# Attention's last steps with four score banks and an earlier, split projection; the last adapter in two halves of 256 tokens

## The chip, the core and the metric

The kernel runs on one core of a Trainium2 chip, in one launch. The metric is the device time in microseconds, the median of three runs. A core has five engines with instruction streams of their own, which meet only at semaphores: TensorE (PE in the profile; its weight loads are PEld), VectorE (DVE), ScalarE (ACT), GpSimd (POOL) and SyncE (SP), which here issues all DMAs.

## The reference

x is (2, 1024, 256): 2048 tokens of 256 features, with a conditioning vector of 64 numbers for each of the two batches. Four layers follow one another.

```
L0: x = x + alpha_a * attention(ada_rmsnorm(x))      16 heads of 16; softmax(q k' / 4) v; output matrix W_o
    x = x + alpha_f * ((silu(h gate') * (h hidden')) out' + out_b),  h = ada_rmsnorm(x), 1024 hidden
L1: x = (layernorm(x) * w + b + tanh(lin(cond))) * w + b
L2: u = (x * s * rsqrt(mean x^2)) up';  val, gate = split(u);  h = val * gelu(gate)
    x = x + quant8(h) ternary(down)'                 h quantized per token to int8, down to -1, 0, 1
L3: x = x + relu(x Wd_b' + bd) Wu_b' + bu            adapter; Wd_b, Wu_b generated per batch from cond
```

The result is x. Everything is computed in fp32 or as sums of split products.

## The kernel before

x lies transposed in SBUF as `x_t`, features on the partitions and the 2048 tokens along them, in four chunks of 512 tokens (`CH`, chunks 0 to 3, called c). Batch 0 is chunks 0 and 1. Matmuls that need fp32 accuracy are made of three fp32r products, high times high, low times high and high times low (`three`, lines 350 to 352); each operand therefore needs a high part (a rounding copy) and a low part (value minus high part).

**Attention** runs over 16 units (a quad of four heads times half of its batch's queries) of eight key tiles: 128 steps g with four score tiles m = 4g to 4g+3. A score (line 1724) is a matmul of 128 keys by 512 queries into one of three PSUM banks (0, 1, 2, by m modulo 3). ScalarE exponentiates each to `probs` (line 1087). `values(g)` (line 1740) multiplies the four probabilities of step g with v into bank 3. The row maxima that the softmax subtracts come from a second set of score tiles (line 1679), two rows a step, in the bank pairs 4-5 and 6-7, reduced by VectorE (line 1355). TensorE's program is: `values(g)`, then the maxima of that step between the scores 4g+7 to 4g+10 (`beside`). A score waits for the exponential of the score three before it. Where no maxima are left (from g = 117), `hold_row` (line 1749) puts four unused matmuls a step in their places.

In the last of these steps the work of chunk 0 begins, tied to steps by `EARLY_AFTER`: `N1` normalizes the attention output (VectorE), `N2` makes its high part (ScalarE, line 1128, after score 476), `N3` its low part (VectorE, line 1411), `W` is the output projection (TensorE, 12 matmuls after step 120), `W1` adds it to x (VectorE, line 1421), `W2` squares (ScalarE, line 1109, after score 488), `W3` sums (VectorE, line 1387), `S` is the statistic's matmul (line 1823, after step 122), `S1` the root (ScalarE, line 1148, with a table load before and after it), `S2` the reciprocal, `S3` the scaling, `S4` the high part and the full value of the normed input (ScalarE, lines 1158 and 1162, two halves each, after score 504), `S5` its low part (VectorE). On GpSimd, `make_ternary` (lines 901, 904, 907) prepares the ternary weights meanwhile; it starts when VectorE has the mean of `down`.

**The token-wise layers** then run in an order written by `schedule()`: a list of steps that every engine walks through, doing its own part of each. `G` are gate and hidden matmuls, `H` the high and low parts of their product, `O` the output matmul, `E`, `E1` its way back to x; `M`, `V`, `R` are the statistics of the layer norm and the rms norm; `U` the up-projection by token tiles t of 128, `Q` the quantization (VectorE, lines 1502 to 1519), `Q1` its rounding copy (ScalarE, line 1202), `T` transposes (TensorE), with their copy (ScalarE, line 1209), `D` the ternary matmul (line 1882) and its scaling (ScalarE, line 1216), `Z` transposes back (line 1890) and adds to x (VectorE, line 1526). The adapter of a chunk is `X1` (high part of x, ScalarE, line 1131), `X2` (low part, GpSimd, line 1015; for chunk 3 VectorE, line 1416), `L` (down matmuls, six of 512 columns), `L1` (Relu, ScalarE, line 1223), `L2` (the same unrounded and its low part, VectorE, lines 1531 and 1535), `Y` (up matmuls, six), `Y1` (sum to `osb`, VectorE, line 1542, and its store, SP). All results of W, S, M, V, R, T, D, Z, L and Y use banks 6 and 7 in turn, each waiting until the one two before has been read (`take_misc`). The list ends, behind the last `U`, with: Z(3,0), D(3,1), Q(3,3), X2(2), L(2), L1, L2, T(3,2), Q1(3,3), Z(3,1), D(3,2), Y(2), Y1(2), T(3,3), Z(3,2), D(3,3), Z(3,3), X1(3), X2(3), L(3), L1, L2, Y(3), Y1(3), where (3,1) is chunk 3, tile 1.

## Time and profile before

| | us |
|---|---|
| median of 3 runs (lowest to highest) | 796.02 (792.11 to 798.87) |
| the profiled execution, and its span | 793.85, 792.1 |
| PE busy (share of the span) | 729.1 (92%) |
| PEld busy | 422.2 (53%) |
| DVE busy | 562.0 (71%) |
| ACT busy | 502.3 (63%) |
| POOL busy | 146.7 (19%) |

A busy share is the time in which at least one instruction of the engine was under way. Attention ends at 453.82 us of the span, the last up-projection at 764.22; the rows below give times from the span's start. In a timeline row stand start, length, engine, line, operation, output and inputs with their shapes, the number of instructions merged, and in brackets the idle time of the engine before it and what ended that. A row of the windows view gives, for a stretch, the busy time and the instructions (x) of each engine, and at its end the granted TensorE clock as a share of full speed, the share of DMA and the GB/s.

### The profile page before, as it was taken

The numbers are of one execution on the slowest core, as the hardware profiler recorded it, in microseconds if no ns is written. First come the engines' busy times: TensorE is split into PE (matmuls) and PEld (weight loads), VectorE is DVE, ScalarE is ACT, GpSimd is POOL, SyncE is SP. The second block draws the span as 40 slices with busy tenths as digits, with TensorE's granted clock in tenths as the row PEclk, the third lists the DMA queues.
The fourth block names the chain that finished last, engine by engine and source line by source line (L and its number), as shares of the span: only waits on it lengthen the run. The fifth ranks groups of instructions, "written<-read, shape, count | busy, mean of one in ns | idle before, by whom it ended". The sixth has DMA issues, their size and how long they took to land.

```text
span 792.1 us, 11062 instructions
## 1 busy us (share of the span) xinstructions
PE 729.1 (92%) x3918; PEld 422.2 (53%) x3918; DVE 562.0 (71%) x653; ACT 502.3 (63%) x850; POOL 146.7 (19%) x135
## 2 busy tenths in 40 slices
PE   7797999999999999999999798999997898898984
PEld 5655334434344444444434276777775675676762
DVE  4486688888988888889981337466578667879673
ACT  4553678778777877777776735355555655456551
POOL 4266102020111100000057148202020011001010
PEclk9999899999999999999999899999998999899996
DMA  5799592634628362420133013100000000000001
GB/s 166 173 288 257 191 294 85 119 98 142 138 82 214 99 143 56 135 49 12 29 108 75 28 47 106 46 10 0 1 1 0 1 0 5 23 1 0 27 1 53
DMA packets 43013, 65.40 MB, mean 83 GB/s; under 512 B 22632, under 2 KB 24936, under 8 KB 39336
## 3 DMA queue, kind: packets, MB, share of 16 engines
q1 hardware_dynamic: 42960, 64.71, 29.9%
q8 instruction: 31, 0.51, 0.3%
q14 instruction: 22, 0.18, 0.1%
HBM read 44.83 MB, written 19.53 MB: 81 GB/s over the span
## 4 chain that ended last, share of the span: by engine, by line
PE 72%; DVE 11%; ACT 6%; issue 4%; DMA 3%; POOL 2%; SPq 2%; ACTq 0%; DVEq 0%; POOLq 0%
PE ps L1724 18%; PE ps L1740 15%; PE ps L350 9%; PE ps L352 8%; PE ps L351 8%; PE ps L1679 7%; DVE neg_max L1355 2%; PE ps L1702 2%; DVE std L1432 2%; PE ps L1823 1%; DMA q_st<-max_parts 1%; PE ps L1882 1%; DVE amax L1502 1%; DVE ht L1516 1%; SPq L580 1%
## 5 line engine op out<-in xcount | busy, mean ns | idle before, releaser
L1355 DVE TENSOR_REDUCE neg_max<-ps 128x1 f32<-128x1024 f32 x256 | 301.0, 1219 | 63.8 <-PE ps L1679 63.5
L1087 ACT ACTIVATE probs<-ps 128x512 f32<-128x512 f32 x512 | 264.8, 605 | 72.0 <-PE ps L1724 72.0
L1724 PE MATMUL ps<-q_st,k_st 50*128 50x512 f32 x384 | 146.5, 457 | 7.4 <-ACT probs L1087 5.8
L1740 PE MATMUL ps<-probs,v_aug 128*17 128x512 f32 x1024 | 138.5, 613 | 0.7 <-ACT probs L1087 0.7
L1724 PEld LDWEIGHTS ps<-q_st,k_st 50*128 50x128 f32 x384 | 65.3, 187 | 119.7 <-ACT probs L1087 106.6
L1679 PE MATMUL ps<-k_st,q_st 48*128 48x512 f32 x384 | 117.7, 445 | 3.2 <-DMA k_st<-d_im 2.8
L1679 PEld LDWEIGHTS ps<-k_st,q_st 48*128 48x128 f32 x384 | 53.4, 188 | 16.9 <-DVE neg_max L1355 5.9
L350 PE MATMUL ps<-up_hi,n_hi 128*128 128x512 f32 x128 | 56.3, 440 | 4.2 <-DVE ht L1492 4.1
L350 PE MATMUL ps<-n_hi,ffn_hi 128*128 128x512 f32 x128 | 55.7, 435 | 0.8 <-issue 0.8
L1470 DVE TENSOR_TENSOR gf<-act_sb,ps 128x512 f32<-128x512 f32 x32 | 21.9, 684 | 47.0 <-ACT act_sb L1174 46.8
L1432 DVE RECIPROCAL std<-std 128x512 f32<-128x512 f32 x12 | 40.2, 3351 | 17.3 <-ACT std L1148 17.3
L352 PE MATMUL ps<-up_lo,n_hi 128*128 128x512 f32 x128 | 51.8, 405 | 0.0
L351 PE MATMUL ps<-up_hi,n_lo 128*128 128x512 f32 x128 | 51.8, 404 | 0.0
L351 PE MATMUL ps<-n_hi,ffn_lo 128*128 128x512 f32 x128 | 51.6, 403 | 0.0
L352 PE MATMUL ps<-n_lo,ffn_hi 128*128 128x512 f32 x128 | 51.4, 401 | 0.0
L1724 PE MATMUL ps<-q_spare,k_spare 50*128 50x512 f32 x128 | 47.9, 447 | 0.0
L1174 ACT ACTIVATE act_sb<-ps 128x512 f32<-128x512 f32 x32 | 19.0, 595 | 38.3 <-PE ps L352 38.2
L1679 PE MATMUL ps<-k_spare,q_spare 48*128 48x512 f32 x128 | 41.5, 438 | 0.4 <-DVE neg_max L1355 0.3
L1492 DVE TENSOR_TENSOR ht<-act_sb,ps 128x512 f32<-128x512 f32 x32 | 21.8, 683 | 26.8 <-ACT act_sb L1195 26.6
L1724 PEld LDWEIGHTS ps<-q_spare,k_spare 50*128 50x128 f32 x128 | 21.6, 184 | 35.2 <-ACT probs L1087 33.1
L1195 ACT ACTIVATE act_sb<-ps 128x512 f32<-128x512 f32 x32 | 19.0, 594 | 33.2 <-PE ps L352 32.3
L870 POOL CAST ffn_hi<-unit_raw 128x768 fp32r<-128x768 f32 x8 | 6.6, 824 | 164.9 <-DMA unit_raw<-in_ffn 164.9
(193 smaller groups left out, 1166.8 us busy)
## 6 DMA issues: line engine op xcount, KB each, us to landing
hyp_w<-in_hyp SPq DMA_DIRECT2D x16, 1024.0 KB, 6.9
d_im<-qk_sb SPq DMA_DIRECT2D x24, 256.0 KB, 6.1
k_st<-d_im SPq DMA_DIRECT2D x12, 384.0 KB, 8.4
q_st<-d_im SPq DMA_DIRECT2D x10, 384.0 KB, 5.8
d_im<-qk_sb SPq DMA_DIRECT2D x24, 128.0 KB, 2.8
d_im<-qk_more SPq DMA_DIRECT2D x12, 256.0 KB, 3.7
unit_raw<-in_ffn SPq DMA_DIRECT2D x8, 384.0 KB, 4.3
x_t<-in_x SPq DMA_DIRECT2D x4, 512.0 KB, 5.6
```

Source lines behind the costliest of these rows:

```text
L350: nc.tensor.matmul(dst, w_hi, x_hi, start=start and i == 0, stop=False)
L351: nc.tensor.matmul(dst, w_lo, x_hi, start=False, stop=False)
L352: last = nc.tensor.matmul(dst, w_hi, x_lo, start=False, stop=stop and i == n - 1)
L1087: nc.scalar.activation(probs[:, score_slot(m)], ps[:, ST_BANK + m % 3, :], ACT.Exp, scale=SCALE).then_inc(exp_done, 1)
L1174: nc.scalar.activation(dst, src, ACT.Silu).then_inc(silu_done, 1)
L1355: nc.vector.tensor_reduce(neg_max[:, u % 2, col:col + 1], ps[:, bank:bank + 2, :].rearrange("p h x -> p (h x)"), axis=AX.X, op=ALU.max, ne ...
L1432: nc.vector.reciprocal(std[:], std[:]).then_inc(rstd_done, 1)
L1470: nc.vector.tensor_tensor(gf[:, n % 2], act_sb[:, u], ps[:, 2 * u + 1, :], ALU.mult).then_inc(gf_done, 1)
L1492: nc.vector.tensor_tensor(ht[:, t % 2, cs(jj)], act_sb[:, u], ps[:, 2 * u, :], ALU.mult).then_inc(ht_done, 1)
L1679: last = nc.tensor.matmul(ps[:, max_bank(n) + half, :], q_st[slot][to, at:at + P], k_st[slot][to, (2 * half + p) * CH:(2 * half + p + 1) * ...
L1724: nc.tensor.matmul(ps[:, ST_BANK + m % 3, :], k_st[slot][to, key:key + P], q_st[slot][to, at:at + CH], start=True, stop=True).then_inc(st_ ...
L1740: last = nc.tensor.matmul(ps[32 * j:32 * j + HD + 1, AV_BANK, :], v_aug[:, quad // NQ * KT + kt, quad % NQ * JH + j, :], probs[:, score_sl ...
```

## The change

- Attention has a fourth score bank from score 471 on: bank 4, the first of the last maxima's, joins 0, 1 and 2. A score waits for the last exponential that read its bank, now the one four before. The order of scores and values on TensorE is the same. `hold_row` writes bank 5, twice a step instead of four times.
- Chunk 0's projection is made in two parts, the first output half after step 119, the second after step 120. The mean of `down` is taken one step earlier.
- `N2`, `W2` and the full value of `S4` move for chunk 0 from ScalarE to VectorE. `S4` follows score 508 instead of 504; `S1` keeps its place behind 496.
- Small results use banks 4 and 5 beside 6 and 7 as soon as the last feed-forward output has been read.
- `L` is ordered so that the four products with the high part come first and the wait for the low part stands behind them, in every chunk.
- The last chunk's adapter is done in two parts of 256 tokens, each with its own high part, low part, matmuls and two stores.
- The end of the list is written out anew (`last_steps`): T(3,3) stands ahead of Y(2), and Z(3,2) behind D(3,3).

```
+LAST_PARTS = 2
...
+    return out[:out.index(("U", NCH - 1, tiles - 1, 1)) + 1] + last_steps()
+
+
+def last_steps():
+
+    p, c = NCH - 2, NCH - 1
+    return [("Z", c, 0), ("D", c, 1), ("Q", c, 3), ("X2", p, 0), ("L", p, 0), ("L1", p, 0),
+            ("L2", p, 0), ("T", c, 2), ("Q1", c, 3), ("Z", c, 1), ("D", c, 2), ("T", c, 3),
+            ("Y", p, 0), ("Y1", p, 0), ("X1", c, 0), ("X2", c, 0), ("D", c, 3), ("Z", c, 2),
+            ("Z", c, 3), ("X1", c, 1), ("X2", c, 1), ("L", c, 0), ("L1", c, 0), ("L2", c, 0),
+            ("L", c, 1), ("L1", c, 1), ("L2", c, 1), ("Y", c, 0), ("Y1", c, 0), ("Y", c, 1),
+            ("Y1", c, 1)]
...
+        ROWLESS = max(g for g in range(STEPS) if plan[g + 1])
+        FOUR = JH * (ROWLESS + 2) - 1
...
+        def score_bank(m):
+
+            if m < FOUR:
+                return ST_BANK + m % 3
+            return (MAX_BANK, *(ST_BANK + (FOUR + i) % 3 for i in range(3)))[(m - FOUR) % 4]
...
-        TAIL = STEPS - KT
-
-        EARLY_AFTER = {TAIL - 2: [("N2", 0)], TAIL: [("W", 0)], TAIL + 1: [("W2", 0)],
-                       TAIL + 2: [("S", 0)], TAIL + 3: [("S1", 0)], TAIL + 5: [("S4", 0)]}
+        EARLY_PE = {ROWLESS + 3: ("W", 0, 0), ROWLESS + 4: ("W", 0, 1), ROWLESS + 6: ("S", 0)}
+        EARLY_ACT = {ROWLESS + 7: ("S1", 0), ROWLESS + 10: ("S4", 0)}
...
+        out_read = steps.index(("E1", NCH - 1))
+        misc_banks, misc_freed, used = [], [], {6: -2, 7: -1}
+        for n, (st, _, free) in enumerate(misc):
+            if 4 not in used and steps.index(st) > out_read:
+                used[4], used[5] = -2, -1
+            bank = min(used, key=used.get)
+            last = used[bank]
+            misc_banks.append(bank)
+            misc_freed.append(misc[last][2] if last >= 0 else
+                              (y_out, 2 * NCH) if bank < 6 else None)
+            used[bank] = n
...
+                    elif kind == "N2" and not c:
+                        dve.wait_ge(onorm_done, 1)
+                        nc.vector.tensor_copy(o4_hi[:], o_c[:]).then_inc(o4_hi_done, 1)
...
+                    elif kind == "W2" and not c:
+                        dve.wait_ge(x1_done, KD)
+                        dve.wait_ge(gen_step, 20)
+                        nc.vector.tensor_tensor(sq[:], xc, xc, ALU.mult).then_inc(sq_done, 1)
...
-                    if m >= 3:
-                        pe.wait_ge(exp_done, m - 2)
+                    if m == FOUR:
+                        pe.wait_ge(max_done, UROWS * UNITS)
+                    elif m >= 3:
+                        pe.wait_ge(exp_done, bank_before(m) + 1)
...
-                        elif hold and scores_now:
-                            hold_row(place // 2, place % 2)
+                        elif hold and scores_now and place < 2:
+                            hold_row()
...
-                        for f in range(KD):
+                        for f in st[2:] or range(KD):
...
-                        pe.wait_ge(o4_hi_done, o4_n["X1", c] + 1)
-                        pe.wait_ge(o4_lo_done, o4_n["X1", c] + 1)
-                        three(pe, dst, [(wd_hi[:, b, k], wd_lo[:, b, k], o4_hi[:, k], o4_lo[:, k])
-                                        for k in range(KD)]).then_inc(l1_ready, 1)
+                        to = part_cols(st)
+                        pe.wait_ge(o4_hi_done, o4_n[("X1", c, st[2])] + 1)
+                        for k in range(KD):
+                            nc.tensor.matmul(dst[:, to], wd_hi[:, b, k], o4_hi[:, k, to],
+                                             start=k == 0, stop=False)
+                            nc.tensor.matmul(dst[:, to], wd_lo[:, b, k], o4_hi[:, k, to],
+                                             start=False, stop=False)
+                        pe.wait_ge(o4_lo_done, o4_n[("X1", c, st[2])] + 1)
```

## Rows read from the trace of the kernel before

**Rows 1.** Windows view (start:end, length, busy by engine, clock, DMA):

```profile
410.58:453.82 43.24, 36.67 (x191) 13.50 (x191) 13.49 (x14) 31.09 (x55) 20.79 (x10) 0.90 0.18 47
...
764.22:792.10 27.88, 14.55 (x73) 9.54 (x71) 12.54 (x22) 8.09 (x11) 0.00 (x0) 0.78 0.10 38
```

**Rows 2.** Timeline (start, length, engine line, operation, idle) of TensorE, attention's end:

```profile
413.48 1.05 PE L1740 MATMUL ps<-probs,v_aug 128*17 128x512 f32 x8
...
415.71 0.49 PE L1724 MATMUL ps<-q_st,k_st 50*128 50x512 f32 x1
416.13 1.05 PE L1740 MATMUL ps<-probs,v_aug 128*17 128x512 f32 x8
...
427.63 1.05 PE L1740 MATMUL ps<-probs,v_aug 128*17 128x512 f32 x8
...
431.59 1.91 PE L1740 MATMUL ps<-probs,v_aug 128*17 128x512 f32 x8
...
436.45 1.05 PE L1740 MATMUL ps<-probs,v_aug 128*17 128x512 f32 x8
...
443.41 1.05 PE L1740 MATMUL ps<-probs,v_aug 128*17 128x512 f32 x8
...
451.16 1.91 PE L1740 MATMUL ps<-probs,v_aug 128*17 128x512 f32 x8 [0.75 <-ACT probs L1087]
453.82 0.77 PE L350 MATMUL ps<-n_hi,ffn_hi 128*128 128x512 f32 x1 [0.75 <-issue]
```

**Rows 3.** Timeline of ScalarE, same stretch:

```profile
415.06 1.09 ACT L1087 ACTIVATE probs<-ps 128x512 f32<-128x512 f32 x2 [0.58 <-PE ps L1724]
...
428.58 1.06 ACT L1109 ACTIVATE sq<-x_t 128x1024 f32<-128x1024 f32 x1 [3.91 <-DVE x_t L1421]
...
443.31 0.81 ACT L1158 ACTIVATE n_hi<-xn,cv 128x512 fp32r<-128x512 f32 x1
...
446.13 3.01 ACT L1087 ACTIVATE probs<-ps 128x512 f32<-128x512 f32 x6
```

**Rows 4.** Timeline of VectorE, same stretch and one operation later:

```profile
420.71 1.22 DVE L1411 TENSOR_TENSOR o_lo<-o_c,o_hi 128x1024 fp32r<-128x1024 f32 x1
...
429.67 0.69 DVE L1387 TENSOR_TENSOR sqs<-sq 128x512 f32<-128x512 f32 x1 [1.18 <-ACT sq L1109]
...
484.05 2.31 DVE L1394 TENSOR_TENSOR xn<-x_t,std 128x1024 f32<-128x1024 f32 x1
```

**Rows 5.** Timeline of GpSimd, same stretch:

```profile
420.90 2.89 POOL L901 TENSOR_SCALAR down<-down,wmean 128x2048 f32<-128x2048 f32 x1 [6.55 <-DVE wmean L1350]
423.87 7.12 POOL L904 TENSOR_SCALAR down<-down 128x2048 f32<-128x2048 f32 x1
```

**Rows 6.** Timeline of TensorE, last token stages:

```profile
734.41 0.47 PE L350 MATMUL ps<-dn_hi,wu_hi 128*128 128x512 f32 x1 [1.23 <-DVE x_t L1526]
...
766.64 0.50 PE L350 MATMUL ps<-o_hi,wd_hi 128*128 128x512 f32 x1 [1.17 <-DVE x_t L1526]
...
773.46 0.62 PE L1874 MATMUL ps<-ident,qb 128*128 128x128 bf16 x8
```

**Rows 7.** Timeline of VectorE, last token stages:

```profile
732.49 0.69 DVE L1535 TENSOR_TENSOR dn_lo<-dnf,dn_hi 128x512 fp32r<-128x512 f32 x1
...
777.41 0.42 DVE L1526 TENSOR_TENSOR x_t<-ps,x_t 128x256 f32<-128x256 f32 x1 [2.31 <-PE ps L1890]
779.00 1.22 DVE L1416 TENSOR_TENSOR o_lo<-x_t,o_hi 128x1024 fp32r<-128x1024 f32 x1 [1.17 <-ACT o_hi L1131]
...
788.53 0.75 DVE L1542 SCALAR_TENSOR_TENSOR osb<-ps,vecs,x_t 128x512 f32<-128x512 f32 x1 [0.53 <-PE ps L352]
```

**Rows 8.** Timeline of ScalarE, the end:

```profile
769.84 1.15 ACT L1202 ACTIVATE qb<-ht,eps 128x1024 bf16<-128x1024 f32 x1
...
776.35 0.47 ACT L1216 ACTIVATE ytok<-ps,amax 128x256 f32<-128x256 f32 x1 [1.22 <-PE ps L1882]
```

**Rows 9.** Windows view of TensorE, matmuls of 256 columns:

```profile
68.01:69.72 1.71, 1.71 (x15) 1.00 0.96 153
```

More of the change, by code:

```diff
@@ L114, in schedule, with chain @@
     behind = [[] for _ in range(len(slots) + NJ)]
-    def chain(c, begin, kinds, places):
+    def chain(c, begin, kinds, places, part=()):
         for group, at in zip(kinds, places):
-            behind[min(begin + at, len(behind) - 1)] += [(kind, c) for kind in group.split()]
+            behind[min(begin + at, len(behind) - 1)] += [(kind, c, *part)
+                                                         for kind in group.split()]
     for c in range(NCH):
@@ L138, in schedule @@
     for c in range(NCH):
-        chain(c, first["U", c] + 2 * tiles + 4, ADAPTER, ADAPTER_AT[c])
+        chain(c, first["U", c] + 2 * tiles + 4, ADAPTER, ADAPTER_AT[c], (0,))
     out = [(kind, 0) for kind in " ".join(NORM).split()] + [(NORM[0], 1)]
@@ L529, in build, with part_no, part_cols, part_at @@
         pair_steps = list(pair_n)
+        def part_no(st):
+            return st[1] + st[2]
+        def part_cols(st):
+            if st[1] < NCH - 1:
+                return slice(0, CH)
+            size = CH // LAST_PARTS
+            return slice(st[2] * size, (st[2] + 1) * size)
+        def part_at(st):
+            to = part_cols(st)
+            return slice(st[1] * CH + to.start, st[1] * CH + to.stop)
         misc = []
@@ L541, in build @@
                     "T": (qt_done, tn + 1), "D": (y_done, tn + 1), "Z": (x4_done, tn + 1),
-                    "L": (dnf_done, c + 1), "Y": (osb_done, 2 * c + f + 1),
-                }.get(kind)
+                    }.get(kind)
+                if kind == "L":
+                    free = dnf_done, part_no(st) + 1
+                if kind == "Y":
+                    free = osb_done, 2 * part_no(st) + f + 1
                 if free:
@@ L1123, in take @@
                         n = o4_n[st]
-                        if n:
+                        if n and not (kind == "X1" and st[2]):
                             act.wait_ge(*o4_read(n - 1))
@@ L1289, in _ @@
                         generated_out(after_score[m])
-                    if m % JH == 0:
-                        for st in EARLY_AFTER.get(m // JH - 1, ()):
-                            if st[0] == "W2":
-                                act.wait_ge(gen_step, 20)
-                            take(st)
+                    if m % JH == 0 and m // JH - 1 in EARLY_ACT:
+                        take(EARLY_ACT[m // JH - 1])
                 sums_out(UNITS - 1)
@@ L1954, in _ @@
                                               min(JH * (g + 3) - 1, last_score)),
-                           g >= rows_end)
-                    for st in EARLY_AFTER.get(g, ()):
-                        if st[0] == "W":
+                           g > ROWLESS)
+                    if g in EARLY_PE:
+                        if EARLY_PE[g][0] == "W":
                             pe.wait_ge(tern_step, 1)
-                        take(st)
+                        take(EARLY_PE[g])
                 pe.wait_ge(exp_done, JH * STEPS)
```

105 lines of the change are left out of this document (62 added, 43 removed).

## The prediction

> **What bounds the kernel now.** I read the windows view first, then the timelines of the two stretches that the diff touches, then the waits between them. The last attention steps take 43.24 us at a mean granted clock of 0.90, the end behind the last up-projection 27.88 us at 0.78; in neither is one engine always busy [rows 1]. So both are chains, and the order of instructions prices them.
>
> A step without maxima is a loop of two engines. TensorE starts the values of step 117 at 413.48; the first new score lets ScalarE begin an exponential at 415.06, 1.58 us later, after 0.58 us of idling; the fourth score waits at 415.71 for that exponential to free one of three banks; the next values start 0.42 later, at 416.13. Period 2.65 us [rows 2, 3]. Three further stalls stand in the stretch: ScalarE waits 3.91 us for chunk 0's projection before it squares [rows 3]; four activations of the first norm hold it from 443.31 to 446.13; values run 1.91 us instead of 1.05 at 431.59 and 451.16, which is the low level (1.2 GHz against 2.4) [rows 2, 3]. Chunk 0's first gate matmul waits for all of it, at 453.82 [rows 2]. Nothing behind can overtake: up's splits, the last denominators and the chunks' loads are released by this end too, so a shift here goes through.
>
> At the end every operation of chunk 3's adapter waits for the one before, over 512 tokens: from the last x_t at 777.41 to the last output at 788.53 + 0.75 [rows 7].
>
> **Attention, step by step.** With four banks the fourth score no longer waits. The next values then need only the exponential: 1.58 + 0.65 (its 0.60 and the signal) = 2.23 us. TensorE's own work, with fewer holding matmuls that ran beside scores anyway, is 1.05 of values and some 1.2 of scores, so it allows the same. Gain 0.42 in each of the eight steps from 116 that no ScalarE work fills: 3.4 us.
>
> - The projection (12 matmuls) is in two halves of some 1.5 us: the same TensorE work, gain nothing by itself. Square and high part go to VectorE. Step 121 to 122 took 427.63 to 431.59, 3.96 us [rows 2]; without ScalarE's wait it takes 2.23. Of this 1.73, 0.42 is counted: 1.3 us.
> - Step 122 to 123 took 4.86 us, 431.59 to 436.45 [rows 2]. It holds one statistic matmul of 1.06 (kept) and the low clock behind the stall. 4.86 less 2.65 and 1.06: 1.15 us, which goes with the stall.
> - The root's step with its two table loads keeps its 4.3 us: nothing.
> - From 443.41 to 451.16 are 7.75 us [rows 2]. In the new order the norm's first activation starts 2.56 after the values of step 125 (two exponentials of that step ahead of it, pitch 0.49), two activations take 1.41 (half of 443.31 to 446.13 [rows 3]), three exponentials follow in 0.98 and the last ends 0.65 later: 5.60 us, gain 2.15. The next norm's low part is ready before that, as reciprocal and scaling are early.
> - From the last values to the gate matmul 2.66 us [rows 2], with 0.86 of low clock in it. I take the full clock here: gain 0.86. The gate's first group itself, 12 matmuls at the low pitch 0.43 instead of 0.23, I leave slow, as an idle of 1.9 us before the last values stays. Fast it would be worth 2.4 more; this is an end of the range. If values stay slow too, 0.86 is lost.
>
> Sum 3.4 + 1.3 + 1.15 + 2.15 + 0.86 = 8.9 us; started exactly from each step it is 9.1, which I use.
>
> Against it: VectorE now makes the high part ahead of the low part, and TensorE's first half wants both at about 420.05. The copy of 1024 elements is not in the trace; it lies between half and all of the 1.22 us of the subtraction [rows 4], I take 0.7. It begins at 417.0, when the mean is ready, so the subtraction ends at 419.0: hidden by one us. But the mean also wakes GpSimd's 2.89 us operation [rows 5]. One VectorE operation beside a GpSimd one took 2.31 instead of 1.2 us [rows 4]. Blocked for GpSimd's whole row, it would end at 421.3, 1.3 late. Ends 0 and 1.3; I take 0.7, between them, since the row at 420.71 ran 1.22 beside the same GpSimd operation [rows 4, 5]. VectorE's other new work (square 1.2, two halves of the norm about 0.55 each) lies where it is idle. Behind the copy on VectorE stand the inversion of one quad's denominators and the outputs of the projection; SP's stores of the inverted values and its loads for chunk 1 wait for the inversion and the low part, but both still come earlier than now, and chunk 1 is needed only behind 453.82. VectorE also takes over the wait for GpSimd's generated weights; GpSimd had been idle 6.55 us at 420.90 [rows 5], so that wait is over before it is reached. Attention: **8.4 us**.
>
> **Between the stretches.** With two more banks after the last chunk's feed-forward output, TensorE's wait of 1.23 at 734.41 for a bank goes [rows 6]; its operand is ready at 733.18 [rows 7]. From there TensorE is the busy engine up to the end: **1.2 us**. Other bank waits before it stand beside a VectorE that is busy throughout: nothing. One wait is added: the first statistic that goes to the new banks waits until ScalarE has read chunk 3's feed-forward output. Queued behind it on TensorE are chunk 0's up-projection and the next token matmuls; its root waits on ScalarE behind a table load anyway, and I take nothing, at worst 1 us. High parts ahead of low parts in chunks 0 to 2: at most the 1 us of one wait, already inside this; nothing.
>
> **The end**, in the old times. The bank wait of 1.17 at 766.64 goes [rows 6], but VectorE's quantization of the last tile, and so ScalarE's qb until 770.99 [rows 8], does not move. The transposes of the last tile then start at 771.02 instead of 773.46 [rows 6]: chunk 2's up-projection no longer stands ahead of them. Transposes to last x_t took 773.46 to 777.83 [rows 6, 7]; the same chain from 771.02, with 0.1 more behind chunk 2's six matmuls, ends at 775.5. Gain 2.3.
>
> Behind it 11.45 us (777.83 to 789.28) shrink. Halves of 256 columns cost TensorE no more: 15 such matmuls in 1.71 us are 0.114 each [rows 9]. Second half: high part 0.7 with its signal; low part 0.72 (the 0.69 of 512 elements [rows 7]); the last two of its six matmuls 0.4, four being done ahead; Relu 0.5 [rows 8]; full part 0.45 and low part 0.42 on VectorE (256 wide: 0.42 [rows 7]): 3.2 us, at 778.7. First half is always one operation ahead. Then four outputs, VectorE-bound, at 0.4 each: 1.65, ending 780.35. So 4.85 for 11.45: gain 6.6. All outputs have four stores where there were two; the landing behind the last takes the 2.8 us that the span shows behind 789.28 either way, as SP issues one in under 0.4. The end: **8.9 us**.
>
> **Sum.** 8.4 + 1.2 + 8.9 = 18.5 us. The profiled execution took 793.85 (span 792.1): 775.3. The shown median, 796.02, is 2.2 above it: 777.5. I predict 776.5, between the two. Own range: 2.4 + 0.7 better, some 4 worse (1.15 + 0.86 of clock, 0.6 port, half slack of 1.4 at the end): 772 to 781.
>
> **Rivals.**
> 1. *The moved square is blocked* (0.10). VectorE's square would start while GpSimd rounds the ternary weights, 7.12 us an operation [rows 5]. For it: the stretched row at 484.05. Against: at 429.67 a sum of two SBUF operands ran its normal 0.69 inside that very operation [rows 4, 5]. If blocked until the second one ends at some 434, the statistic comes 5.6 late: 782. The Trainium skill (SBUF — State Buffer, Who interferes with whom) says that a VectorE operation with two SBUF inputs and a GpSimd operation that reads SBUF exclude each other for a whole instruction. By that rule 782 would be the time; the trace agrees at 484.05 and not at 429.67.
> 2. *Four banks buy nothing* (0.13): TensorE's program keeps values ahead of the first new score, so if scores plus values fill the 2.65 us already, or the end's halves queue behind each other (first half's outputs ahead of the second's Relu chain), 3.4 and some 2 are lost: 782. Against: 0.42 of real waiting at 415.71.
> 3. *The clock stays low* (0.03). Holding matmuls fall from four to two a step. If TensorE worked at 1.2 GHz from step 117 to the gate, a step would take 3.8 (431.59 with its scores) instead of 2.23: ten steps +16, projection +2.4: 794; each later group of 12 adds 2.4, and from four of them on, about 463, the kernel is slower: 804 and more. Against: the gaps get shorter than before. The Trainium skill (TensorE: Matmul & The Clock Gate, A second HAM failure mode: psum-queue depth-cycling) warns that short idles between groups of matmuls which cycle through banks make the clock oscillate; by it this rival would hold. The trace agrees only in part: low at 431.59 and 451.16, high in the steps between.
>
> **Chances.** Forecast 0.73, rivals 0.10, 0.13, 0.04. The range reaches to both 782s and takes 1.5 for the runs' own spread: 771 to 784. One per cent, 8 us, is what a measurement can tell: the first three cases lie under 788, but for 0.02 of them, so faster 0.94; the third rival is half within and half beyond, so within 0.04, slower 0.02.
>
> **What would show it.** Right: periods of 2.23 between values; no ScalarE wait of 3.9 before a VectorE square; the first gate matmul some 32 us behind the values of step 117 (now 453.82 - 413.48 = 40.3); transposes of the last tile ahead of chunk 2's up-projection; last x_t to last output in 4.9. Wrong: a VectorE product of 5 us and more; values of 1.9 in most steps; a wait on a bank or a store between the adapter's halves.

## The result

The changed kernel takes **785.03 us** (median of 4 executions, 783.17 to 786.67), the one before 794.07 (4 executions, 787.91 to 798.87): ratio 0.9893, 95% interval 0.9851 to 0.9934. It is faster, with the whole interval below 1, but by about half of what was predicted: 9.0 us (1.1%) instead of the summed 18.5. The forecast was 776.5, and 785.0 lies outside its range of 771 to 784. The profiled execution took 786.67, span 784.8, against 793.85 and 792.1.

The two spans, cut at the same instructions (values of step 116, chunk 0's first gate matmul, end of the last up-projection, end of the last output):

| stretch | before | after | difference | predicted |
|---|---|---|---|---|
| start to the values of step 116 (same code) | 410.58 | 412.05 | +1.5 | 0 |
| attention's last steps | 43.24 | 40.60 | -2.6 | -8.4 |
| between the stretches | 310.4 | 311.7 | +1.3 | -1.2 |
| the end | 25.06 | 17.80 | -7.3 | -8.9 |
| landing of the last store | 2.8 | 2.7 | -0.1 | 0 |

The windows view of the changed kernel (start:end, length, busy time and count of PE, PEld, DVE, ACT, POOL, then granted clock, DMA share, GB/s), to be read against [rows 1]:

```profile
412.05:452.65 40.60, 33.95 (x173) 12.08 (x173) 22.22 (x18) 27.86 (x51) 21.38 (x10) 0.84 0.19 50
764.33:784.80 20.47, 13.14 (x85) 10.15 (x83) 12.90 (x27) 8.34 (x13) 0.00 (x0) 0.91 0.14 52
```

In the end the clock rose from 0.78 to 0.91; in attention it fell from 0.90 to 0.84, where the prediction took the full clock. TensorE's timeline shows both things that went wrong there:

```profile
429.63 1.05 PE L1815 MATMUL ps<-probs,v_aug 128*17 128x512 f32 x8
...
434.58 1.10 PE L1897 MATMUL ps<-sqs,mean_w 128*128 128x512 f32 x2 [2.77 <-DVE sqs L1443]
435.60 1.05 PE L1815 MATMUL ps<-probs,v_aug 128*17 128x512 f32 x8
...
438.36 0.98 PE L1799 MATMUL ps<-q_st,k_st 50*128 50x512 f32 x2 [1.04 <-ACT probs L1141]
439.34 1.50 PE L1815 MATMUL ps<-probs,v_aug 128*17 128x512 f32 x8
...
442.77 1.91 PE L1815 MATMUL ps<-probs,v_aug 128*17 128x512 f32 x8
...
449.99 1.91 PE L1815 MATMUL ps<-probs,v_aug 128*17 128x512 f32 x8 [0.75 <-ACT probs L1141]
452.65 0.77 PE L364 MATMUL ps<-n_hi,ffn_hi 128*128 128x512 f32 x1 [0.75 <-issue]
```

The step from 429.63 to 435.60 takes 5.97 us, with a wait of 2.77 for VectorE's sum of squares. Behind 439.34 the values take 1.91 instead of 1.05: the lower of the clock's two levels. VectorE, same stretch and one product later:

```profile
418.43 0.68 DVE L1466 CAST o_hi<-o_c 128x1024 fp32r<-128x1024 f32 x1
419.14 2.88 DVE L1469 TENSOR_TENSOR o_lo<-o_c,o_hi 128x1024 fp32r<-128x1024 f32 x1
...
428.30 1.23 DVE L1487 TENSOR_TENSOR sq<-x_t 128x1024 f32<-128x1024 f32 x1
429.56 4.87 DVE L1443 TENSOR_TENSOR sqs<-sq 128x512 f32<-128x512 f32 x1
...
489.96 2.71 DVE L1545 TENSOR_TENSOR g_lo<-gf,g_hi 128x512 fp32r<-128x512 f32 x1
```

and GpSimd:

```profile
418.62 2.33 POOL L955 TENSOR_SCALAR down<-down,wmean 128x2048 f32<-128x2048 f32 x1 [2.80 <-DVE wmean L1406]
421.03 7.97 POOL L958 TENSOR_SCALAR down<-down 128x2048 f32<-128x2048 f32 x1
429.08 7.39 POOL L961 TENSOR_SCALAR tern<-down 128x2048 bf16<-128x2048 f32 x1
...
489.78 2.34 POOL L1060 TENSOR_TENSOR o_c<-o_c,l_c 128x1024 f32<-128x1024 f32 x1 [0.89 <-DMA l_c<-d_r]
```

Three VectorE operations with two SBUF operands started beside a GpSimd operation and were held: 2.88 instead of 1.22 us, 4.87 instead of 0.69, 2.71 instead of 0.69. The square, which rival 1 feared for, took its normal 1.23. The third is why the middle got slower in this profile: at 492.81 TensorE has waited 4.49 us for that low part, where it waited 3.47 in the kernel before. There the same GpSimd operation met the next low part, for which nobody waits. Experiment 1 shows that the changed kernel does not meet this third collision in every execution.

The end is as predicted in its last part. VectorE:

```profile
776.69 0.42 DVE L1595 TENSOR_TENSOR x_t<-ps,x_t 128x256 f32<-128x256 f32 x1 [0.27 <-PE ps L1964]
777.80 0.69 DVE L1475 TENSOR_TENSOR o_lo<-x_t,o_hi 128x512 fp32r<-128x512 f32 x1 [0.68 <-ACT o_hi L1186]
...
780.46 1.67 DVE L1614 SCALAR_TENSOR_TENSOR osb<-ps,vecs,x_t 128x256 f32<-128x256 f32 x4
```

Last x_t to last output: 777.11 to 782.13, 5.0 us (predicted 4.85). The last x_t itself came 12.8 us behind the up-projection instead of 11.3, since the up matmuls of chunk 2's adapter ran at the low level, one every 0.43 us instead of every 0.23.

**How the runs below are read.** The code up to the values of step 116 is the same in all kernels of this study, yet in 13 profiled executions that point lies between 408.3 and 416.9 us. Over 103 executions, each kernel about its own mean, the span falls by 0.54 us for each 0.001 of mean granted clock; the kernel before went from 782.6 us at 0.975 to 800.4 at 0.951. So medians of 4 to 10 executions tell 3 us apart badly, and the stretches of a trace, at a known level, tell tenths. Both are given.

### The profile page after: what moved, and what is told of

Read it like the earlier page. It is cut to its first block, busy times and chain, and to the rows that moved or that the text cites. A ratio compares the mean times of both kernels' runs of the same rounds, so it can differ in the third digit from the quotient of the medians.

```text
span 784.8 us, 11065 instructions
## 1 busy us (share of the span) xinstructions
PE 727.5 (93%) x3912; PEld 422.3 (54%) x3912; DVE 571.2 (73%) x662; ACT 499.6 (64%) x848; POOL 147.2 (19%) x135
## 4 chain that ended last, share of the span: by engine, by line
PE 72%; DVE 13%; ACT 5%; issue 4%; DMA 3%; POOL 2%; SPq 2%; DVEq 0%; ACTq 0%; POOLq 0%
PE ps L1799 18%; PE ps L1815 16%; PE ps L364 8%; PE ps L1752 8%; PE ps L365 7%; PE ps L366 7%; DVE std L1501 2%; PE ps L1775 2%; DVE amax L1571 1%; DVE ht L1585 1%; DMA q_st<-max_parts 1%; PE ps L1897 1%; DVE sqs L1443 1%; DVE xn L1450 1%; SPq L634 1%
## 5 line engine op out<-in xcount | busy, mean ns | idle before, releaser
L1799 PE MATMUL ps<-q_st,k_st 50*128 50x512 f32 x384 | 144.9, 462 | 3.0 <-ACT probs L1141 2.0
L1815 PE MATMUL ps<-probs,v_aug 128*17 128x512 f32 x1024 | 141.1, 624 | 1.4 <-ACT probs L1141 1.3
L1752 PE MATMUL ps<-k_st,q_st 48*128 48x512 f32 x384 | 120.0, 452 | 3.2 <-DMA k_st<-d_im 2.9
```

The costliest lines, as they stand in the source:

```text
L1752: last = nc.tensor.matmul(ps[:, max_bank(n) + half, :], q_st[slot][to, at:at + P], k_st[slot][to, (2 * half + p) * CH:(2 * half + p + 1) * ...
L1799: nc.tensor.matmul(ps[:, score_bank(m), :], k_st[slot][to, key:key + P], q_st[slot][to, at:at + CH], start=True, stop=True).then_inc(st_re ...
L1815: last = nc.tensor.matmul(ps[32 * j:32 * j + HD + 1, AV_BANK, :], v_aug[:, quad // NQ * KT + kt, quad % NQ * JH + j, :], probs[:, score_sl ...
```

## Experiments

**1. The end as before, new attention.**

```diff
-LAST_PARTS = 2
+LAST_PARTS = 1
-    return out[:out.index(("U", NCH - 1, tiles - 1, 1)) + 1] + last_steps()
+    return out
```

> The changed kernel with its end undone: the last adapter in one piece of 512 tokens and the old order of the last steps; attention as changed. Theory A (the attention part lost its gain to GpSimd's operations and to the low clock behind them, the end gained nearly all it was to gain): against the kernel before, attention's part is 2.6 us shorter (steps 116 to the first gate matmul 40.6 instead of 43.2), the middle is up to 2 longer, and the last up-projection to the end takes about 26 to 28 us as before (20.5 in the changed kernel); the whole lies within 3 us of the kernel before. Theory B (both parts share the loss): the stretch behind the last up-projection stays near 23 and the whole gains 4.

Measured: 786.14 us (10 executions; ratio to before 0.993, 0.9891 to 0.9968). The end takes 24.72 us again instead of 17.80, which is the clean reading; attention (38.53) and the middle (309.8) happened to be shorter, so the medians differ by 1.1 only. That is 6.4 us below the 792.57 of the kernel before, run beside it, where theory A had at most 3 and theory B 4: the medians bear out neither. The sum of squares took 4.87 us here too, started 0.5 us into GpSimd's third operation: this collision repeats.

The third collision does not. Up to the last up-projection the code is that of the changed kernel, yet GpSimd's scaling of chunk 2 missed the low part on the path and met the next one:

```profile
485.83 2.38 POOL L1060 TENSOR_TENSOR o_c<-o_c,l_c 128x1024 f32<-128x1024 f32 x1 [1.94 <-DMA l_c<-d_r]
```

```profile
484.96 0.68 DVE L1545 TENSOR_TENSOR g_lo<-gf,g_hi 128x512 fp32r<-128x512 f32 x1
...
486.35 2.41 DVE L1545 TENSOR_TENSOR g_lo<-gf,g_hi 128x512 fp32r<-128x512 f32 x1
```

Counted from the values of step 116, that operation starts at 77.3 us here and at 77.7 in the changed kernel's profile, but the first gate matmul at 38.5 and at 40.6: the scaling follows its load, and the longer low stretch of attention had moved the gate products onto it.

**2. Attention as before, new end.** Three banks; high part, square and full value on ScalarE; the projection in one step; four holding matmuls.

```diff
-            if m < FOUR:
-                return ST_BANK + m % 3
-            return (MAX_BANK, *(ST_BANK + (FOUR + i) % 3 for i in range(3)))[(m - FOUR) % 4]
+            return ST_BANK + m % 3
...
-        EARLY_PE = {ROWLESS + 3: ("W", 0, 0), ROWLESS + 4: ("W", 0, 1), ROWLESS + 6: ("S", 0)}
+        EARLY_PE = {ROWLESS + 4: ("W", 0), ROWLESS + 6: ("S", 0)}
```

> The changed kernel with attention undone: three score banks, projection in one piece, high part, square and full value on ScalarE, four holding matmuls a step; the end as changed. Theory A: steps 116 to the first gate matmul take 43.2 us again, the middle loses the 2 us it lost to the shifted start and gains the 1.1 of the bank wait, and the end takes 20.5: the whole is 8 to 9 us faster than the kernel before, as fast as the changed kernel or 1 us faster. Theory B: the whole is only 4 to 5 us faster.

Measured: 782.37 us (4 executions; 0.9898, 0.9816 to 0.9979), so not above the changed kernel: as it stands, the new attention brings nothing that these medians can tell. The old attention took 40.42 us here against 43.24 in the profile of before, with the same code: values of 1.05 in every step, the high level throughout, where 43.2 had been expected. So 2.8 of the 43.24 us were low clock of that one execution.

```profile
408.32:448.74 40.42, 33.78 (x191) 12.87 (x191) 13.53 (x14) 31.10 (x55) 20.94 (x10) 1.00 0.18 47
```

**3. GpSimd's rounding and clamping left out** (one operation of the three, so the ternary weights are not those of the reference).

```diff
-                    nc.gpsimd.tensor_scalar(down[:], down[:], wmean[:, 2:3], MAGIC,
-                                            ALU.mult, ALU.add).then_inc(tern_step, 1)
...
-                    nc.gpsimd.tensor_scalar(tern[:], down[:], -1.0, 0.0,
-                                            ALU.max, ALU.add).then_inc(tern_step, 1)
+                    nc.gpsimd.tensor_scalar(tern[:], down[:], wmean[:, 2:3], 0.0,
+                                            ALU.mult, ALU.add).then_inc(tern_step, 3)
```

> The changed kernel with GpSimd's rounding and clamping of the ternary weights left out: one operation of about 2 us instead of three with 17.7 in all. Theory A (VectorE's sum of squares waited for the third GpSimd operation, and the idle TensorE behind it brought the low clock): the sum takes 0.7 instead of 4.9 us, the statistic's matmul waits for nothing, and the steps behind it run at 2.4 GHz (values 1.05), so that the first gate matmul comes 34 to 36 us behind the values of step 116 instead of 40.6; the whole gains 5 to 6 on the changed kernel. Rival C (the clock falls because there are fewer holding matmuls and gaps at the table load and the norm): only the 2.7 of the wait are gained, values of 1.9 us stay in steps 125 to 127, and the gate matmul comes at 38.

Measured: 776.94 us (0.9831, 0.9761 to 0.9902). The step with the statistic takes 3.17 us instead of 5.97, attention 36.25, just above theory A's 34 to 36: values of 1.91 stay in one step, 124. The low part still takes 2.88 here, beside the one GpSimd operation that is left.

**4. The same GpSimd work, held back by two waits.**

```diff
                     pool.wait_ge(tern_step, 2)
+                    pool.wait_ge(o4_lo_done, 1)
...
                     pool.wait_ge(tern_step, 4)
+                    pool.wait_ge(sqs_done, 1)
```

> All work kept: GpSimd's first ternary operation waits for VectorE's low part of chunk 0, its third for the sum of squares. Theory A: low part 1.2 instead of 2.9 us, sum 0.7 instead of 4.9, no wait of TensorE for either; the first gate matmul 34 to 35 us behind the values of step 116, unless the scaling of the norm (two operands in SBUF, about 25 us behind those values) is now the one that is blocked by the third operation, up to 3 us more on VectorE, which the norm's first activation has to spare. Whole: 6 us less than the changed kernel. Rival C: 2.7 + 0.7 less, 38.

Measured: **776.44 us** (4 executions, 772.30 to 779.99; 0.9803, 0.9711 to 0.9896). All the work is there, nothing is held up but GpSimd, which has time. Its timeline and VectorE's:

```profile
417.71 1.99 POOL L956 TENSOR_SCALAR down<-down,wmean 128x2048 f32<-128x2048 f32 x1 [4.71 <-DVE o_lo L1471]
419.78 7.12 POOL L959 TENSOR_SCALAR down<-down 128x2048 f32<-128x2048 f32 x1
426.98 7.09 POOL L963 TENSOR_SCALAR tern<-down 128x2048 bf16<-128x2048 f32 x1
```

```profile
416.30 1.23 DVE L1471 TENSOR_TENSOR o_lo<-o_c,o_hi 128x1024 fp32r<-128x1024 f32 x1
...
424.76 1.23 DVE L1489 TENSOR_TENSOR sq<-x_t 128x1024 f32<-128x1024 f32 x1
426.02 0.69 DVE L1445 TENSOR_TENSOR sqs<-sq 128x512 f32<-128x512 f32 x1
```

Low part 1.23 instead of 2.88, sum 0.69 instead of 4.87; step 119 to 120 takes 3.69 instead of 4.43, the statistic's step 3.16 instead of 5.97. Attention still took 37.46, with values of 1.91 in steps 125 to 127; 34 to 35 had been expected, so the low level is not explained by the two waits that are gone. The 8.6 us between the medians (785.0 and 776.4) are more than the 0.7 and 2.8 that the steps show; the mean granted clock over the executions, 0.969 here and 0.963 in the changed kernel, goes with another 3, and the rest is within the scatter.

**5. Four holding matmuls a step** (experiments 5 to 9 and 11 build on 4).

```diff
-                        elif hold and scores_now and place < 2:
+                        elif hold and scores_now:
```

> The kernel of e4 with four holding matmuls in each step from 117 on, as before the change, instead of two (all on bank 5). In e4 (776.4 us, attention 37.5 us) values still took 1.91 us instead of 1.05 in steps 125 to 127, from a TensorE idle of 1.74 us at 432.7 on. Theory A: the low clock comes from that idle, behind the statistic and the root with its table loads; two more holding matmuls in the steps do not fill it, as ScalarE's table load holds the third score. So values stay at 1.91 in 125 to 127, and since TensorE is the bound of a 2.22 us step, each of some eight steps gets 0 to 0.45 longer: 776.5 to 780. Rival C (the clock stays low for want of holding matmuls): values of 1.05 everywhere, steps 124 to 127 lose 3.4 us in all: 773 to 775.

Measured: 780.90 us (0.9854, 0.9819 to 0.9889). Values to values, TensorE:

```profile
416.14 1.05 PE L1817 MATMUL ps<-probs,v_aug 128*17 128x512 f32 x8 [0.50 <-ACT probs L1143]
...
418.73 1.05 PE L1817 MATMUL ps<-probs,v_aug 128*17 128x512 f32 x8
```

2.59 us instead of 2.22, and values of 1.91 in 125 to 127 as in experiment 4. The two more lengthen the step, and they don't raise the clock: its mean over the executions is 0.970, beside 0.969 in experiment 4. With four holding matmuls the fourth bank alone brings 0.06 of the 0.43 us of a step; the removal of two was needed for the rest. Three banks with two holding matmuls were not run. The time is just above the 776.5 to 780 that were expected.

**6. Fillers in the idles**: six matmuls in step 123, three in step 126.

```diff
+                FILL = {STEPS - 5: 6, STEPS - 2: 3}
...
+                        if fill and place == (1 if scores_now else 0):
+                            for _ in range(fill):
+                                hold_row()
```

> The kernel of e4 with six more matmuls of 512 columns between the second and the third score of step 123, where TensorE idles 1.74 us, and three behind the last score, where it idles 0.75 us; they write the bank of the holding matmuls, which nobody reads. They need 1.4 and 0.7 us at the high level, so they fit into the idles. Theory A: the low clock behind the idle is a term of its own, and it is worth 4.44 + 3.09 + 3.84 + 3.37 + 2.67 = 17.4 us from the values of step 123 to the gate in e4 against 4.34 + 2.23 + 5.60 + 1.80 = 14.0 at the high level: 3.4 us, and up to 2.4 more if the gate's first group runs high too. Values at 1.05 us in 124 to 127, attention 34 us, 771 to 773. Rival: the level falls whatever fills the idle (or falls one idle later, behind the last values); then attention stays 37 us and the time 776 to 777.

Measured: 776.62 us (0.9795, 0.9754 to 0.9836). The profile is as expected, attention 34.12 and values of 1.05; the time is not: no lower than in 4. And experiments 7 and 8, which have the same attention without fillers, also ran it at the high level (34.10 and 34.28 us). So the fillers are not what did it, and the expectation of 771 to 773 was wrong.

**7. GpSimd's second operation begins between two VectorE operations.**

```diff
                     pool.wait_ge(tern_step, 3)
+                    pool.wait_ge(x1_done, 1)
```

> The kernel of e4 with GpSimd's second ternary operation (7.12 us) held until the first half of chunk 0's projection is added, so that it begins at about 421.1 us and VectorE's square of two SBUF operands, at 424.8 us, finds it 3.7 us into its run. In the runs so far such VectorE operations ran freely when they began 5.0 us and more into the GpSimd operation, and one that began 0.5 us into it was let go 4.7 us into it. Theory P1 (GpSimd's operation holds VectorE up in its first 4.7 us only): the square takes 1.23 + 1.0 = 2.2 us, the attention is at most 0.3 us longer than in e4, 776.5. Theory P2 (it is held for the whole operation, to 428.2): the square takes 4.6 us, the statistic comes 1.5 to 2 us late, 778. Theory P3 (only an operation that begins together with GpSimd's is held): the square takes 1.23 us, 776.4.

Measured: 777.64 us (6 executions, 771.20 to 781.97; 0.9803, 0.9760 to 0.9847). VectorE and GpSimd:

```profile
424.63 2.00 DVE L1490 TENSOR_TENSOR sq<-x_t 128x1024 f32<-128x1024 f32 x1
426.67 0.69 DVE L1446 TENSOR_TENSOR sqs<-sq 128x512 f32<-128x512 f32 x1
```

```profile
421.04 7.12 POOL L960 TENSOR_SCALAR down<-down 128x2048 f32<-128x2048 f32 x1 [1.48 <-DVE x_t L1484]
```

The square needs 2.00 us, 0.77 more than its 1.23, and ends at 426.63 while GpSimd's operation runs to 428.16. So it was let go at 425.40, 4.36 us into that operation: theory P1, which had 2.2 us for the square. P2 wanted 4.6 us, P3 1.23. The windows view of this execution, the one nearest to the high level throughout:

```profile
409.07:443.17 34.10, 29.02 (x174) 10.95 (x173) 17.16 (x18) 27.77 (x51) 20.01 (x10) 0.99 0.23 59
750.27:769.30 19.03, 11.73 (x85) 9.00 (x83) 12.84 (x27) 8.34 (x13) 0.00 (x0) 1.00 0.15 55
```

**8. New order of the last steps, the last adapter in one part.**

```diff
-LAST_PARTS = 2
+LAST_PARTS = 1
...
-            ("Y", p, 0), ("Y1", p, 0), ("X1", c, 0), ("X2", c, 0), ("D", c, 3), ("Z", c, 2),
-            ("Z", c, 3), ("X1", c, 1), ("X2", c, 1), ("L", c, 0), ("L1", c, 0), ("L2", c, 0),
-            ("L", c, 1), ("L1", c, 1), ("L2", c, 1), ("Y", c, 0), ("Y1", c, 0), ("Y", c, 1),
-            ("Y1", c, 1)]
+            ("Y", p, 0), ("Y1", p, 0), ("D", c, 3), ("Z", c, 2),
+            ("Z", c, 3), ("X1", c, 0), ("X2", c, 0), ("L", c, 0), ("L1", c, 0), ("L2", c, 0),
+            ("Y", c, 0), ("Y1", c, 0)]
```

> The kernel of e4 with the last chunk's adapter in one part of 512 tokens, but with the new order of the last steps, the two extra banks and the high part ahead of the low part. It tells what the halves alone are worth. In e4 from the last up-projection to the last output took 16.40 us: 11.4 to the last x_t and 5.0 behind it. Theory A: the 11.4 stay, and the 5.0 become the old chain of 11.45 us at the low clock that it had before the change, or 9.0 us as where its second half ran at the high level: tail 20.4 to 22.8, time 780.4 to 782.9. Rival: the order is worth nothing by itself, because chunk 3's last transposes wait for VectorE's quantization in both orders, and the halves carry the whole gain: then the last x_t comes as late as with the old end, 13.6 to 15.7 behind the up-projection, and the tail is 24.7 to 25.1, 785.

Measured: 782.81 us (0.9875, 0.9836 to 0.9914), end 20.69, within theory A; the rival's 24.7 is out. VectorE:

```profile
766.89 0.42 DVE L1596 TENSOR_TENSOR x_t<-ps,x_t 128x256 f32<-128x256 f32 x1 [0.42 <-PE ps L1965]
768.48 1.23 DVE L1476 TENSOR_TENSOR o_lo<-x_t,o_hi 128x1024 fp32r<-128x1024 f32 x1 [1.17 <-ACT o_hi L1187]
...
773.79 1.45 DVE L1615 SCALAR_TENSOR_TENSOR osb<-ps,vecs,x_t 128x512 f32<-128x512 f32 x2 [1.05 <-PE ps L365]
```

The chain in one part takes 767.31 to 775.24, **7.9 us**, all at the high level; it took 9.0 in experiment 1 (its first six matmuls low) and 11.45 in the kernel before (all twelve low). Against 7.9 the halves are worth 2.9, not 6.6; the other 3.5 of the 11.45 were clock.

**9. No holding matmul at all.**

```diff
-                        elif hold and scores_now and place < 2:
-                            hold_row()
```

> The kernel of e4 without any holding matmul in the steps from 117 on. At the high level its plain steps take 2.22 us, with four holding matmuls (e5) 2.59. Theory A (TensorE is the bound of the step as soon as the fourth bank is there: values 1.05, scores and two holds 1.17): without the holds the step falls below 2.22, down to four exponentials at a pitch of 0.49, 2.0 us; the eight steps give 1 to 2 us, 774.5 to 775.5, unless the level falls. Theory L (the loop from the values by the first new score and its exponential to the next values sets 2.23, as the prediction summed it; the holds are hidden): 2.22 as in e4, 776.5. Rival C (the clock stays low for want of holding matmuls): values at 1.91 us from 118 on, over 785.

Measured: 778.14 us (0.9789, 0.9752 to 0.9827). TensorE:

```profile
413.38 1.05 PE L1817 MATMUL ps<-probs,v_aug 128*17 128x512 f32 x8 [0.50 <-ACT probs L1143]
414.37 0.98 PE L1801 MATMUL ps<-q_st,k_st 50*128 50x512 f32 x4
415.61 1.05 PE L1817 MATMUL ps<-probs,v_aug 128*17 128x512 f32 x8 [0.26 <-ACT probs L1143]
```

The period stays 2.23, now with 0.26 us of idling ahead of the values: the loop by the first new score and its exponential sets it, as the prediction summed it, and two holds fit in. Values are low in 125 to 127, as in experiments 4 and 5. This profile also dates GpSimd's hold to a tenth:

```profile
421.46 7.12 POOL L959 TENSOR_SCALAR down<-down 128x2048 f32<-128x2048 f32 x1
```

```profile
425.76 1.30 DVE L1489 TENSOR_TENSOR sq<-x_t 128x1024 f32<-128x1024 f32 x1
```

The square began 4.30 us into GpSimd's operation and took 0.07 more than its 1.23: let go 4.37 us in, as in experiment 7.

**10. The changed kernel, with GpSimd's scaling of chunk 2 held behind the low part that it had delayed.**

```diff
                         pool.wait_ge(ol_loaded, 16 * 2 * KD * (c + 1))
+                        if c == 2:
+                            pool.wait_ge(g_lo_done, 6)
```

> The changed kernel (785.0 us) with one wait more: GpSimd's scaling of chunk 2's attention output (2.34 us, at 489.78) is held until VectorE's low part of the gate product at 489.96 is done, which took 2.71 us beside it and for which TensorE waited 4.5 us. The attention part is left as it is. Theory (the collision is a term of its own, off the attention): from the eighth activation of the gate loop on, the kernel is 2.1 us earlier in relation to the gate than the changed one, the middle takes 309.6 instead of 311.7 us, time 783. GpSimd's operation now meets the low part at 493.4 instead, for which nobody waits, as in the kernel before. Rival (the chunk's loads or its projection are late, and something else sets the same time): the middle stays at 311.7, 785.

Measured: 781.23 us (6 executions, 776.08 to 787.65; 0.9836, 0.9788 to 0.9883). VectorE and GpSimd:

```profile
493.35 0.68 DVE L1547 TENSOR_TENSOR g_lo<-gf,g_hi 128x512 fp32r<-128x512 f32 x1
494.73 2.36 DVE L1547 TENSOR_TENSOR g_lo<-gf,g_hi 128x512 fp32r<-128x512 f32 x1
```

```profile
494.17 2.38 POOL L1062 TENSOR_TENSOR o_c<-o_c,l_c 128x1024 f32<-128x1024 f32 x1 [1.89 <-DVE g_lo L1547]
```

The low part on the path takes 0.68, the next one, off the path, gets the collision. The middle takes 309.8 us, as expected, against 311.7 in the profile of the changed kernel. Counted by ScalarE's activations of the gate products, that profile loses 2.1 us on the kernel before from the eighth to the ninth of them; here that loss is gone. But the middle takes 309.8 in experiment 1 too, whose code has no such wait and whose profile has no such collision. So the 2.1 us are the price of the collision where it happens; how often it happens, and so what this wait is worth in the median, was not shown.

**11. Without the two extra banks.**

```diff
-            if 4 not in used and steps.index(st) > out_read:
-                used[4], used[5] = -2, -1
```

> The kernel of e4 without the two extra banks for the statistics, the tokens and the adapter; the order of the last steps and the halves stay. Prediction's own step: the bank wait near the end of the feed-forward is worth 1.2 us, so the middle takes 1.1 to 1.2 more at the place where it took 734.41 in the kernel before. In the end the first adapter matmul of chunk 2 waits 1.2 us for a bank again, which the prediction called hidden behind VectorE's quantization; the halves alternate between two banks, and each up-projection's output has to be read before the next takes its bank: 0 to 1.5 us more. In all 1.2 to 2.7 above e4: 777.6 to 779. Rival (the banks are worth nothing, the order alone is): 776.4.

Measured: 778.55 us (0.9783, 0.9747 to 0.9819), 2.1 above experiment 4. TensorE and VectorE near the end of the middle:

```profile
726.31 0.47 PE L364 MATMUL ps<-dn_hi,wu_hi 128*128 128x512 f32 x1 [1.13 <-DVE x_t L1595]
```

```profile
724.54 0.69 DVE L1605 TENSOR_TENSOR dn_lo<-dnf,dn_hi 128x512 fp32r<-128x512 f32 x1
```

and in the changed kernel:

```profile
734.46 0.51 PE L364 MATMUL ps<-dn_hi,wu_hi 128*128 128x512 f32 x1 [1.08 <-DVE dn_lo L1605]
```

```profile
733.71 0.69 DVE L1605 TENSOR_TENSOR dn_lo<-dnf,dn_hi 128x512 fp32r<-128x512 f32 x1
```

TensorE's idle is nearly the same, 1.13 and 1.08 us, but what ends it is not: with the extra banks it is the low part, without them the reading of the bank. From the start of that low part, on a VectorE that is busy throughout, the matmul comes 0.75 us later in the changed kernel, 1.77 here and 1.92 in the kernel before [rows 6, 7]. TensorE idles on all the same because it is earlier by then: its wait for the statistic some 12 us ahead is 2.56 us with the extra banks, 3.41 in the kernel before and 3.40 here. Over the whole place every kernel with the extra banks gains 1.1 us on the kernel before, this one 0.2. In the end the last x_t comes 12.6 us behind the up-projection and the chain behind it takes 5.5, all at the high level; experiment 4 took 11.4 and 5.0 at the same level. So the banks are worth 1.0 us in the middle and 1.7 in the end, as much as the expectation allowed.

## Why the prediction was wrong

**What held.** The period: 2.22 to 2.23 (predicted 2.23), and the formula for it (experiment 9). The early projection: 3.69 a step, no ScalarE wait before a square. The last norm steps: 5.57 us from the values of 125 to those of 127 in experiment 7 (2.22 + 3.35), predicted 5.60. The bank wait: 1.1 against VectorE's low part, predicted 1.2 (experiment 11), though TensorE's own idle there stays. The end's last chain: 5.0, predicted 4.85; the last x_t 11.4 us behind the up-projection in experiment 4, predicted 11.3 (in the changed kernel 12.8, at the low level). The attention stretch as a whole takes 34.1 us with GpSimd out of the way and the clock high; the prediction's 43.24 - 8.4 is 34.8, and the 0.7 between them is its allowance for GpSimd.

**Step that failed: what lies beside GpSimd.** The prediction looked at two places where a moved operation meets GpSimd, the low part (0.7, right: the step took 4.43 instead of 3.69) and the square (not blocked, right). It did not look at the operation behind the square. Of the sum of squares at 429.67 it had read that such an operation runs freely inside GpSimd's 7.12 us one [rows 4, 5], and took that for a property of the pair. It was one of the place in time: that row began 5.8 us into the operation. Moved earlier relative to GpSimd, the sum started 0.5 us into the third operation and took 4.87: 2.8 us on the path. The same again in the middle, where the prediction had nothing against its gain of 1.2: 2.1 us in this profile, because everything behind attention moved against loads that have their own time. Together 4.9 us, and with the 0.7 5.6, in the profiled execution. The low part and the sum of squares are shown by experiment 4, which leaves the work in and only shifts it, and the step of 5.97 us stands in all three profiles of the changed attention as it is (the changed kernel, 1 and 10). The collision in the middle stands in the changed kernel's profile alone: experiment 1 misses it with the same code, and experiment 10 shows that the wait keeps it off the path.

Rival 1 had this mechanism, on the wrong operation and with 0.10. The rule of the Trainium skill that it named (SBUF — State Buffer, Who interferes with whom) says of VectorE's two-port modes that whoever issues first has the shared pair of ports for the whole instruction, and of VectorE operations with two SBUF inputs that they contend with GpSimd's reads. Joined as the prediction joined them, the two would hold the VectorE operation for GpSimd's whole instruction. At 489.96 the trace agrees nearly: let go 2.2 us into an operation of 2.34. In the long ones it does not: the sum of squares ended at 434.43, 2.0 us ahead of its GpSimd operation, the square of experiment 7 1.5 us ahead. By the rule the sum would have been held to 436.47 instead of 433.74, and would have cost 5.5 us of TensorE's time instead of 2.8.

**Step that failed: the low clock as a gain.** The prediction counted 1.15 and 0.86 us of low clock in attention as gone with the stall, and 11.45 us as the price of the old chain. The old attention at the high level takes 40.42 us (experiment 2) and the old chain 7.9 (experiment 8). So at one level the change is worth 40.4 - 34.1 = 6.3 in attention, 1.1 at the bank, and in the end 13.6 + 7.9 (the old order's last x_t [rows 7], where the granted clock was 1.00, and the one-part chain) less 16.4 = 5.1: 12.5 us, not 18.5. Less 5.6 for the collisions that leaves 6.9, beside a measured 7.3 in the profile and 9.0 in the medians.

The rest of 18.5 hung on where the low level falls. It falls behind idles of 1 to 3 us, but not behind each: TensorE's idle of 1.74 us in step 123 was followed by values of 1.91 in experiment 4 and by values of 1.05 in 7 and 8. Three profiles of one attention code (4, 8 and 11) took 37.5, 34.3 and 38.2 us, from this alone. Of the kernels with the collisions away (4, 6, 7) the mean granted clock is 0.969 to 0.972 over all executions, 0.961 for the kernel before: at 0.54 us per 0.001 that is some 4 us more for experiment 4 beside the 12.5, which comes to the 16 that it shows (776.4, against 792.6 for the kernel before, run beside it). That is a reckoning from the means, and the assignment of the 4 us to single idles was not shown.

**Rival 2** (four banks buy nothing) fell by the period, but its mechanism was near: with four holding matmuls a step takes 2.59 us with the fourth bank against 2.65 without (experiment 5). What the prediction called 0.42 us of real waiting at 415.71 is the distance from that score to the next values; the row shows no idle before it. **Rival 3** (the clock stays low for want of holds) fell by values of 1.05 from step 116 to 123 with two holds and with none (experiment 9). Its chance stands as 0.03 at the rival and as 0.04 in the sum. Of the prediction's own list of what would prove it wrong, "a VectorE product of 5 us" nearly came true, as a sum of squares of 4.87.

**Open.** In the kernels with the new attention ScalarE's activations lose 0.35 us between the fourteenth and the fifteenth gate product; no run looked into it. Whether the low level follows a certain kind of idle could not be told: the one kernel with fillers ran as fast as the ones without. How often the collision in the middle happens was not measured, nor what three banks with two holding matmuls would take.

## What to carry to other kernels

- If a change moves VectorE operations with two SBUF operands, lay their new times over GpSimd's timeline, all of them and not only the moved one, and also those far behind, where GpSimd follows a DMA's time. Waits on GpSimd that let the short VectorE operations go first cost nothing here and brought 3.5 us in the steps concerned (experiment 4).
- A row that ran undisturbed beside another engine says so for its phase only. Note how far into the other operation it began.
- Price a chain at one clock level. Low-level time in the one profile of before is not a gain of the change: here it made 5.5 of 18.5 us (1.15, 0.86 and 3.5). Look for the same code at the other level, and compare stretches rather than medians when the same first stretch scatters by 8.6 us.

## What the runs showed of the hardware

- GpSimd's long operation holds VectorE up only in its first part: let go 4.36 us into 7.12 (experiment 7), 4.37 into 7.12 (experiment 9), 4.7 into 7.39 (after). The last one started while VectorE's square still ran and took 0.30 more than the undisturbed 7.09; if that stood at its beginning, the hold is 4.4 us here too. Operations that began 5.0 and more into it ran their normal time (experiments 2 and 4). In the short ones the hold lasted nearly to the end: 2.2 us of 2.34 in the operation of two tensors, 2.2 of 2.33 in the multiply and add (the low part at 419.14, after).
- GpSimd's time is not set by the size alone: 128x2048 with multiply and add took 1.99 us, with add and min 7.12, with max and add 7.09 (experiment 4). The fast one also takes one of its factors from a tensor, the slow ones have two constants; no run separates this from the functions. Writing bf16 is not what makes the third slow: the profile of experiment 3 has 2.25 us for a multiply and add with that output:

```profile
415.31 2.25 POOL L955 TENSOR_SCALAR tern<-down,wmean 128x2048 bf16<-128x2048 f32 x1 [2.86 <-DVE wmean L1400]
```

- The hold works both ways: GpSimd's multiply and add took 2.89 us where it began inside VectorE's subtraction [rows 4, 5], 2.33 inside VectorE's copy (418.43, after), and 1.99 beside neither (experiment 4).
